# Cross-attention scores of all four batches moved in front of the first row maxima, with bias and scaling on ScalarE

### What does this kernel compute?

```python
def xattn(teacher_logits, teacher_features, Wq, bq, Wk, bk):
    query = einsum('bnc,dc->bnd', teacher_features, Wq) + bq     # (4, 256, 128)
    key = einsum('bnc,dc->bnd', teacher_features, Wk) + bk
    energy = einsum('bnd,bmd->bnm', query, key)                  # (4, 256, 256)
    attention = softmax(energy, axis=-1)
    return einsum('bln,bmn->blm', teacher_logits, attention)
x = layernorm(x + self_attn(x, wq, wk, wv, wo))    # 32 heads of 8, 8 key heads, causal
x = layernorm(x + xattn(x, ctx_1024, Wq, bq, Wk, bk))
x = layernorm(x + ffn(x, ...))                     # 8 experts, top 2, and a shared expert
```

### Which lines change?

All stages `xa_qk`, `xa_energy` and `xa_flip` (with their upper-case readers) leave the four bodies and go into `START`: between the first projection and the second, with the last transposition among the first maxima. The bias is added by ScalarE, not by VectorE; the scaling of the softmax rows too, while VectorE keeps the reciprocal. The transposed weights get one buffer per batch, not two in all. The weights, the bias and the context are loaded at the very start. The split of the router's weights becomes a stage of its own (`WR`). The positions of nearly all other stages are drawn anew, in the feed-forward steps too (`spread` of a step now follows the first product group of the next step).

```diff
 START = [
...
+    (4.618, "proj", 0, 0), (7.108, "turn_v", 0, 0), (11.705, "xa_qk", 0, 0), (19.433, "xa_energy", 0, 0),
+    (22.06, "xa_qk", 1, 0), (25.083, "PROJ", 0, 0), (26.221, "TURN_V", 0, 0), (26.248, "XA_QK", 0, 0),
+    (26.593, "XA_ENERGY", 0, 0), (29.621, "xa_energy", 1, 0), (30.433, "XA_QK", 1, 0), (31.59, "XA_SCALE", 0, 0),
+    (31.91, "XA_FLIP", 0, 0), (32.325, "xa_flip", 0, 0), (33.229, "XA_ENERGY", 1, 0), (33.484, "xa_qk", 2, 0),
+    (33.561, "XA_QK", 2, 0), (33.663, "XA_SCALE", 1, 0), (33.882, "XA_FLIP", 1, 0), (34.849, "XA_ENERGY", 2, 0),
+    (35.541, "xa_energy", 2, 0), (35.837, "xa_flip", 1, 0), (35.869, "XA_QK", 3, 0), (36.142, "BY_HALF", 0, 0),
+    (36.272, "xa_qk", 3, 0), (36.293, "xa_energy", 3, 0), (36.567, "XA_SCALE", 2, 0), (40.417, "XA_FLIP", 2, 0),
+    (42.022, "xa_flip", 2, 0), (42.475, "XA_ENERGY", 3, 0), (42.627, "proj", 1, 0), (44.084, "XA_SCALE", 3, 0),
+    (44.085, "PROJ", 1, 0), (44.969, "XA_FLIP", 3, 0), (55.873, "ROUTE", 0, 0), (61.188, "xa_flip", 3, 0),
...
 MX = [
...
+    [44.085, 55.414, 55.415, 55.416, 55.417, 55.823, 56.192, 56.631, 58.379, 64.732, 66.494, 67.507, 67.993,
...
 BODY_0 = [
-    (-26.757, "BY_HALF", 1, 0), (12.18, "XA_QK", 0, 0), (12.345, "xa_qk", 0, 0), (14.477, "times_v", 0, 0),
-    (15.797, "xa_energy", 0, 0), (16.798, "XA_ENERGY", 0, 0), (16.81, "MAX_PARTS", 1, 0), (17.42, "times_v", 0, 1),
...
 FFN = [
-    (0.153, "gate_up", 0, 0), (1.416, "gate_up", 0, 1), (2.626, "SILU", 0, 0), (2.93, "spread", 0, 0),
-    (3.14, "PROD", 0, 0), (4.885, "HID", 0, 0), (5.724, "HID_LO", 0, 0), (6.427, "HID_HI", 0, 0),
+    (0.153, "gate_up", 0, 0), (2.083, "gate_up", 0, 1), (2.626, "SILU", 0, 0), (3.14, "PROD", 0, 0),
+    (4.793, "spread", 0, 0), (4.885, "HID", 0, 0), (5.724, "HID_LO", 0, 0), (6.427, "HID_HI", 0, 0),
     (8.599, "down", 0, 0),
 ]
...
-        attT = [sb(f"attT{i}", [P, TC, T]) for i in range(2)]
+        attT = [sb(f"attT{i}", [P, TC, T]) for i in range(B)]
...
             load(wqkv_s[:], w_qkv, ld["wqkv"])
             load_xT(0)
+            load(xaw_s[:], xa_w, ld["xaw"])
+            load(xab_s[:], xa_b, ld["xab"])
+            load_ctxT(0)
...
             load_xT(1)
-            load(xaw_s[:], xa_w, ld["xaw"])
-            load(xab_s[:], xa_b, ld["xab"])
+            for a in range(1, B):
+                load_ctxT(a)
...
                 if b == 1:
-                    for a in range(B):
-                        load_ctxT(a)
...
+            def xa_qk(b, u):
+                act.wait_ge(xqk_done, b + 1)
+                if b == 0:
+                    act.wait_ge(ld["xab"], 16)
+                else:
+                    act.wait_ge(xen_done, b)
+                for j in range(2):
+                    nc.scalar.activation(xaqk[:, j, :], M0[:, j * T:(j + 1) * T], ACT.Identity,
+                                         bias=xab_s[:, j:j + 1]).then_inc(xqk_sb, 1)
+
+            def xa_scale(b, u):
+                act.wait_ge(xar_done, b + 1)
+                for r in range(TC):
+                    nc.scalar.activation(xae[:, r, :], xae[:, r, :], ACT.Copy, scale=xar[:, r:r + 1]).then_inc(xatt_done, 1)
+
...
-                if b >= 2:
-                    act.wait_ge(xm_done, b - 1)
-                copy(attT[b % 2][:, :, :].rearrange("p c t -> p (c t)"), M0[:, :]).then_inc(attT_done, 1)
+                copy(attT[b][:, :, :].rearrange("p c t -> p (c t)"), M0[:, :]).then_inc(attT_done, 1)
...
-                for j in range(2):
-                    ve.tensor_scalar(xaqk[:, j, :], M0[:, j * T:(j + 1) * T], xab_s[:, j:j + 1], None,
-                                     ALU.add).then_inc(xqk_sb, 1)
...
-                step(ve.reciprocal(xar[:], xal[:]))
-                settle()
-                for r in range(TC):
-                    ve.tensor_scalar(xae[:, r, :], xae[:, r, :], xar[:, r:r + 1], None, ALU.mult).then_inc(xatt_done, 1)
+                ve.reciprocal(xar[:], xal[:]).then_inc(xar_done, 1)
```

More of the change, by code:

```diff
@@ L115 @@
 MX = [
[8 rows of a table removed]
[8 rows of a table added]
 ]
 START = [
[L126 to L130, removed]
@@ L131 @@
-    (517.293, "fold", 3, 0),
+    (4.618, "proj", 0, 0), (7.108, "turn_v", 0, 0), (11.705, "xa_qk", 0, 0), (19.433, "xa_energy", 0, 0),
[3 more added lines that the diff above has]
+    (33.561, "XA_QK", 2, 0), (33.663, "XA_SCALE", 1, 0), (33.882, "XA_FLIP", 1, 0), (34.849, "XA_ENERGY", 2, 0),
@@ new lines @@
+    (35.541, "xa_energy", 2, 0), (35.837, "xa_flip", 1, 0), (35.869, "XA_QK", 3, 0), (36.142, "BY_HALF", 0, 0),
+    (36.272, "xa_qk", 3, 0), (36.293, "xa_energy", 3, 0), (36.567, "XA_SCALE", 2, 0), (40.417, "XA_FLIP", 2, 0),
+    (42.022, "xa_flip", 2, 0), (42.475, "XA_ENERGY", 3, 0), (42.627, "proj", 1, 0), (44.084, "XA_SCALE", 3, 0),
+    (44.085, "PROJ", 1, 0), (44.969, "XA_FLIP", 3, 0), (55.873, "ROUTE", 0, 0), (61.188, "xa_flip", 3, 0),
+    (67.346, "MAX_PARTS", 0, 0), (75.724, "route", 0, 0), (100.817, "WR", 0, 0), (103.24, "MAX_PARTS", 0, 1),
@@ L132 @@
+    (103.965, "route", 0, 1), (107.263, "ROUTE", 0, 1), (237.696, "ROWS_LG", 0, 0), (300.104, "fold", 0, 0),
+    (328.52, "ROWS_LG", 1, 0), (400.645, "fold", 1, 0), (505.762, "ROWS_LG", 2, 0), (507.859, "fold", 2, 0),
+    (515.106, "ROWS_LG", 3, 0), (515.913, "fold", 3, 0),
 ]
 BODY_0 = [
-    (-26.757, "BY_HALF", 1, 0), (12.18, "XA_QK", 0, 0), (12.345, "xa_qk", 0, 0), (14.477, "times_v", 0, 0),
-    (15.797, "xa_energy", 0, 0), (16.798, "XA_ENERGY", 0, 0), (16.81, "MAX_PARTS", 1, 0), (17.42, "times_v", 0, 1),
@@ L136 @@
[L136 to L139, removed]
+    (-43.829, "BY_HALF", 1, 0), (11.9, "times_v", 0, 0), (13.675, "times_v", 0, 1), (15.089, "turn_v", 1, 0),
+    (17.651, "TURN_V", 1, 0), (18.19, "MAX_PARTS", 1, 0), (18.493, "times_v", 0, 2), (19.04, "route", 1, 0),
@@ L140 @@
+    (19.059, "ROUTE", 1, 0), (21.184, "PROJ", 2, 0), (21.364, "TIMES_V", 0, 0), (21.984, "proj", 2, 0),
+    (88.775, "BY_HALF", 2, 0), (97.661, "WEIGHTS", 0, 0),
 ]
 BODY_1 = [
-    (-90.353, "TURN_GATE", -2, 0), (1.259, "turn", -1, 0), (1.574, "TURN", -1, 0), (2.463, "times_v", -1, 3),
-    (2.605, "TIMES_V", -1, 1), (2.706, "times_v", -1, 4), (2.784, "times_v", -1, 5), (6.254, "turn", -1, 1),
-    (6.346, "TURN", -1, 1), (8.743, "FLIP_Y", -1, 0), (9.574, "flip_y", -1, 0), (10.49, "wo", -1, 0),
@@ L145 @@
[L145 to L153, removed]
+    (-35.404, "turn", -1, 0), (-7.697, "TURN", -1, 0), (1.854, "times_v", -1, 3), (1.967, "times_v", -1, 4),
+    (3.04, "TURN_GATE", -2, 0), (3.064, "TIMES_V", -1, 1), (3.186, "times_v", -1, 5), (6.725, "TURN", -1, 1),
@@ new lines @@
+    (7.124, "turn", -1, 1), (9.174, "FLIP_Y", -1, 0), (10.248, "flip_y", -1, 0), (11.971, "wo", -1, 0),
+    (11.978, "NORM1", -1, 0), (12.174, "NORM1", -1, 1), (12.514, "TIMES_V", 0, 0), (12.605, "times_v", 0, 0),
+    (12.617, "times_v", 0, 1), (12.714, "times_v", 0, 2), (14.816, "flip_x1", -1, 0), (17.392, "FLIP_X1", -1, 0),
+    (18.867, "TURN_V", 1, 0), (18.873, "turn_v", 1, 0), (20.371, "ROUTE", 1, 0), (20.54, "MAX_PARTS", 1, 0),
+    (20.824, "NORM2", -1, 0), (20.934, "xm", -1, 0), (20.958, "route", 1, 0), (21.533, "NORM2", -1, 1),
@@ L154 @@
+    (21.625, "proj", 2, 0), (21.686, "PROJ", 2, 0), (22.394, "WEIGHTS", 0, 0), (22.656, "FLIP_X2", -1, 0),
+    (39.651, "BY_HALF", 2, 0), (42.446, "LOGITS", -1, 0), (43.503, "SCORES", -1, 0), (43.91, "GATES", -1, 0),
+    (100.017, "flip_x2", -1, 0), (100.053, "logits", -1, 0), (119.149, "turn_gate", -2, 0),
 ]
 BODY_2 = [
-    (-77.252, "times_v", -1, 3), (-44.377, "times_v", -1, 4), (1.059, "turn", -1, 0), (1.156, "times_v", -1, 5),
-    (2.375, "TIMES_V", -1, 1), (3.399, "TURN", -1, 0), (5.566, "TURN_GATE", -2, 0), (5.803, "TURN", -1, 1),
@@ L158 @@
[L158 to L167, removed]
+    (-77.922, "times_v", -1, 3), (0.033, "times_v", -1, 4), (0.487, "TIMES_V", -1, 1), (1.233, "times_v", -1, 5),
@@ new lines @@
+    (2.958, "TURN", -1, 0), (4.292, "turn", -1, 0), (6.886, "TURN", -1, 1), (8.688, "turn", -1, 1),
+    (9.72, "TURN_GATE", -2, 0), (11, "turn_gate", -2, 0), (11, "flip_y", -1, 0), (11.013, "wo", -1, 0),
[3 rows of a table added]
+    (21.847, "NORM2", -1, 1), (22.282, "route", 1, 0), (22.513, "TURN_V", 1, 0), (22.735, "ROUTE", 1, 0),
+    (25.692, "WEIGHTS", 0, 0), (26.72, "FLIP_X2", -1, 0), (36.517, "LOGITS", -1, 0), (39.169, "turn_v", 1, 0),
+    (39.702, "SCORES", -1, 0), (40.092, "GATES", -1, 0), (76.992, "flip_x2", -1, 0), (88.073, "logits", -1, 0),
@@ L168 @@
+    (110.138, "proj", 2, 0), (204.668, "PROJ", 2, 0),
 ]
 BODY_3 = [
[L170 to L173, removed]
@@ L174 @@
-    (15.819, "XA_QK", 0, 0), (15.904, "NORM1", -1, 0), (16.378, "XA_ENERGY", 0, 0), (16.637, "NORM1", -1, 1),
-    (17.177, "times_v", 0, 1), (17.588, "times_v", 0, 2), (19.101, "XA_SCALE", 0, 0), (19.338, "xa_flip", 0, 0),
-    (20.42, "XA_FLIP", 0, 0), (21.13, "TIMES_V", 0, 0),
+    (-58.463, "TURN", -1, 0), (-57.961, "times_v", -1, 3), (-13.502, "times_v", -1, 4), (1.321, "times_v", -1, 5),
```

(55 more changed lines are left out.)

### What did one profiled run look like?

One profiled execution on the slowest core, in us unless ns is written; L12 is line 12 of the kernel. 1 busy time (PEld: TensorE's weight loads), 2 busy tenths in 40 slices (PEclk: granted clock), 3 DMA queues, 4 the chain that ended last, 5 costly groups with the idle time before them and its releaser, 6 DMA issues. The chain is left out here.

```text
span 323.2 us, 4513 instructions
## 1 busy us (share of the span) xinstructions
PE 283.8 (88%) x1568; PEld 184.7 (57%) x1570; DVE 193.7 (60%) x451; ACT 124.9 (39%) x239; POOL 116.6 (36%) x127
## 2 busy tenths in 40 slices
PE   8586599879987799789989989999999999999990
PEld 4432234437453354416348777878878878887870
DVE  5479589358988889763625885633334333232476
ACT  3100166755563644656763613522221221222220
POOL 6000043523324333353540443135765543322341
PEclk9799689999999999979999999999999999999997
DMA  5549200230002400010001011001223000000002
GB/s 145 158 131 312 53 3 0 67 112 2 0 0 66 122 0 2 1 54 4 0 0 51 10 39 51 1 2 49 58 90 97 0 2 1 0 2 0 1 32 97
DMA packets 11630, 14.68 MB, mean 45 GB/s; under 512 B 2125, under 2 KB 9021, under 8 KB 11480
## 3 DMA queue, kind: packets, MB, share of 16 engines
q1 hardware_dynamic: 10888, 13.74, 14.2%
q10 hardware_dynamic: 720, 0.66, 0.7%
HBM read 9.17 MB, written 1.05 MB: 32 GB/s over the span
## 5 line engine op out<-in xcount | busy, mean ns | idle before, releaser
L1261 POOL TENSOR_SCALAR_AFFINE_SELECT probs<-probs 128x512 f32<-128x512 f32 x64 | 40.6, 639 | 99.5 <-ACT probs L863 99.5
L863 ACT ACTIVATE probs<-bank 128x512 f32<-128x512 f32 x96 | 54.8, 599 | 42.4 <-PE bank L603 41.0
L1279 POOL TENSOR_TENSOR h_lo<-hid,h_hi 128x512 fp32r<-128x512 f32 (+1 forms) x28 | 36.3, 1295 | 64.6 <-ACT h_hi L815 64.6
L1003 DVE TENSOR_REDUCE negmax<-bank 128x2 f32<-128x384 f32 (+3 forms) x88 | 52.6, 639 | 9.7 <-PE bank L576 8.9
L925 ACT ACTIVATE sg<-bank 128x512 f32<-128x512 f32 (+1 forms) x28 | 16.7, 597 | 82.1 <-PE bank L773 82.1
L1203 DVE TENSOR_TENSOR gu<-bank,sg 128x512 f32<-128x512 f32 (+1 forms) x28 | 19.3, 690 | 45.3 <-PE bank L773 27.5
L603 PE MATMUL bank<-QT,KZ 128*128 128x512 bf16 x96 | 35.4, 407 | 5.0 <-DMA QT<-mrow 2.8
L773 PE MATMUL bank<-x2T_hi,w_hi 128*128 128x512 f32 (+1 forms) x112 | 38.1, 421 | 0.0
L773 PE MATMUL bank<-x2T_lo,w_hi 128*128 128x512 f32 (+1 forms) x112 | 35.1, 394 | 0.0
L773 PE MATMUL bank<-x2T_hi,w_lo 128*128 128x512 f32 (+1 forms) x112 | 35.0, 393 | 0.0
L576 PE MATMUL bank<-KZ,QT 128*128 128x128 bf16 (+3 forms) x128 | 32.3, 310 | 0.0
(11 more groups left out here) (123 smaller groups left out, 406.7 us busy)
## 6 DMA issues: line engine op xcount, KB each, us to landing
w_in<-w_ffn SPq DMA_DIRECT2D x14, 384.0 KB, 3.0
QT<-part_q SPq DMA_DIRECT2D x19, 128.0 KB, 2.4
xT_s<-x_T SPq DMA_DIRECT2D x4, 256.0 KB, 3.2
x_s<-x_tok SPq DMA_DIRECT2D x1, 1024.0 KB, 9.2
out<-x_s SPq DMA_DIRECT2D x4, 256.0 KB, 2.0
KD<-part_k SPq DMA_DIRECT2D x24, 32.0 KB, 1.9
QT<-part_q ACTq DMA_DIRECT2D x5, 128.0 KB
ctxT_s<-ctx_T SPq DMA_DIRECT2D x4, 128.0 KB, 3.1
```

The source lines that it names most:

```text
L863: nc.scalar.activation(probs[:, slot % RING, k, :], ST[n % 2][:, :], ACT.Exp, scale=SCALE).then_inc(exp_done, 1)
L1003: ve.tensor_reduce(negmax[:, i, :, p:p + per].rearrange("p a n -> p n a"), o, AX_X, ALU.max, negate=True).then_inc(max_done, 1)
L1261: gp.affine_select(out=t, in_=t, compare_op=ALU.is_ge, fill=0.0, base=0, pattern=[[0, REP], [1, P]], channel_multiplier=-1).then_inc(causa ...
L1279: gp.tensor_tensor(h_lo[n % 2][0:fn, :], hid[n % 2][0:fn, :], h_hi[n % 2][0:fn, :].bitcast(F32), ALU.subtract).then_inc(hlo_done, 1)
```

### What were the times without the change?

| | |
|---|---|
| median of 3 runs | 324.42 us (324.19 to 324.8) |
| the profiled execution | 325.14 us, span 323.2 us |
| busy in the span | PE 283.8 us (88%), DVE 193.7 us (60%), ACT 124.9 us (39%), POOL 116.6 us (36%) |
| start of the span to the first score product | 36.68 us |
| largest shares of the chain that ended last | PE bank L773 22%, PE bank L801 12% (feed-forward) |

### Faster or slower?

The edit cost 4.3% of the run time.

The changed kernel takes 338.38 us against 324.31 us in the same session, a ratio of 1.043 (1.038 to 1.048): about 14 us slower. Its profiled execution took 337.76 us with a span of 335.9 us, against 325.14 us and 323.2 us, so 12.7 us of span are to be explained. One of its four executions ran at a lower mean clock (0.933 against 0.951 to 0.968) and is left out of the ratio.

A forecast was written before the change was run, and what follows sets the result against it. The prediction took TensorE as nearly the limit in the bodies and a barely overlapping chain in front. Front plus 13.5 us, bodies minus 11 us and clock plus 1 us made plus 3.5 us: 328 us, range 320 to 335 us.

The forecast's parts named there:

- What the bodies give back: Bodies of the four batches: about 10 us less TensorE work and a few shorter waits, minus 11 us.
- What the front costs: Ahead of the first score product: second projection and maxima 15.5 us later, context loads give back 2 us, net plus 13.5 us.
- the chain of the four batches: In front: one batch at a time in M0 and M1, little overlap, about 4.5 us a batch.
- The 1 us that I had added for the clock: In front: TensorE's clock may sink in the gaps there, plus 1 us.
- most of it on ScalarE: In the front's chain: most of each batch's about 4.5 us was said to lie on ScalarE.
- The context loads: In front: context loads no longer stand ahead of the maxima's own transfer, which gives back 2 us.
- The feed-forward steps: Behind the bodies: the feed-forward keeps TensorE full either way, so no change in time.
- The way to the other side: Bodies also lose much of TensorE's idle time in batch tails, give 18 us; kernel ends at 320 us; faster 0.28.

### Why the direction was right and the time was not

**Main cause.** Where they now stand, the scores of all four batches cost 18.9 us of span, because the second projection and everything behind it wait for them; in the old bodies this work had cost 3.3 us. The changed kernel without this work has a span of 317.0 us, with it 335.9 us; the kernel before without it 319.9 us, with it 323.2 us. Of the 18.9 us, 17.9 us are there when the first score product starts (51.64 us with the work, 33.70 us without). The newly drawn order with its early loads gives back 319.9 - 317.0 = 2.9 us. So the difference of the spans, 12.7 us, splits into 18.9 - 3.3 - 2.9 us. Each span is that of one execution. (The timed runs, taken in two sessions, give 1.043 against 0.977 of the kernel before for the changed kernel with and without this work, some 21 us, with about 3 us of uncertainty; in the old bodies the work cost 1.4 to 5.9 us by them.) The old order with nothing but the scores, their engines and the loads moved takes 337.83 us, as the changed kernel does, so the new order is not to blame.

**What the bodies give back: the step that failed.** I took 11 us off the bodies, from about 10 us of TensorE work in them and some waits, because TensorE is busy there most of the time. They gave 3.4 us between the first score product and the first feed-forward product. The step that failed is to take TensorE's work for time of the kernel. The work itself was sized about right: its own records in the old bodies make 10.9 us (queries and keys 4.2, energies 4.2, transpositions 2.5 us). But with all of it left out TensorE's busy time fell by only 283.8 - 277.0 = 6.8 us, and the span by only 3.3 us. (Records of neighbouring products overlap, by group they add up to some 149 us in 116.5 us of busy time, so not all of a group comes off the total.) TensorE's idle time in the bodies rose instead, from 16.0 to 19.3 us after the move: freed TensorE time became waiting. With the scores merely left out of the old order its waits there for the exponentials rose from 2.0 to 3.9 us and those for the row maxima from 1.4 to 3.4 us, and the bodies took 129.4 us with TensorE busy for 109.68 us. After the move it was 129.1 and 109.77 us.

**What the front costs.** I said that the chain of the four batches takes 4.5 us each, that the second projection comes near 28 us and not at 12.11 us, that the maxima come 15.5 us later and the first score product 13.5 us later. Measured: 4.4 us each, 30.79 us, 17.3 us later (19.91 to 37.18 us) and 15.0 us later (36.68 to 51.64 us). (From 12.11 to 28 us is 15.9 us, so the sum was a little off by itself.) The mechanism held, and the term was 1.5 us short. The first batch started at 10.92 us and had the longer round: its four energy passes took 2.07 us and the query and key passes behind them 1.70 us, those of the next round 1.13 and 1.10 us, which makes 1.5 us. The granted clock was a mean of 0.56 of 2.4 GHz from 14.0 to 17.7 us and 1.00 from there to 31 us, so these two groups ran mostly at the lower of the two levels, 1.2 GHz. TensorE had waited 1.63 and 2.03 us just before. The 1 us that I had added for the clock belongs here.

**Which step makes the chain long.** I had put most of it on ScalarE. The trace does not bear this out. ScalarE's rows over one round:

```profile
20.38 0.60 ACT L816 ACTIVATE attT<-bank 128x512 f32<-128x512 f32 x1 [0.86 <-PE bank L640]
...
22.26 0.84 ACT L912 ACTIVATE xaqk<-bank,xab_s 128x256 f32<-128x256 f32 x2 [0.37 <-PE bank L723]
22.99 0.90 ACT L918 ACTIVATE xae<-xae,xar 128x256 f32<-128x256 f32 x2
24.75 0.60 ACT L816 ACTIVATE attT<-bank 128x512 f32<-128x512 f32 x1 [0.86 <-PE bank L640]
```

The copy of the first batch's transposed weights out of the shared bank `M0` starts at 20.38 us. The third batch's query and key passes need that bank and start at 21.12 us, their bias starts at 22.26 us and the energy passes at 23.15 us. Behind these in TensorE's order comes the second batch's transposition, into `M0` again, at 24.12 us, and its copy at 24.75 us. So 1.6 us of this round of 4.4 us lie on ScalarE (copy 0.74, bias 0.89 us, each up to the start of TensorE's next step) and 2.7 us on TensorE. The exponentials and the scaling do not lie on it: the scaling had ended at 23.89 us, before the transposition's turn came at 24.12 us. With bias and scaling back on VectorE the period stayed at 4.4 us and the first exponential at 52.03 us against 52.28 us; of the two exchanged steps only the bias lies on the round, and its two additions take 0.88 us on VectorE and 0.84 us on ScalarE.

From 9 to 31 us TensorE and ScalarE were each busy for 12.07 us of 22, VectorE for 6.32 us: the round is made of stages that wait for each other. With two pairs of banks, double buffers and an order that uses them, and bias and scaling on VectorE, the second projection came 3.3 us sooner than with bias and scaling on VectorE alone, and the span went from 333.8 to 331.2 us: a part of the front is waiting for the one pair of banks, the rest was not taken apart further. Mixing the chain with the first batch's maxima gained nothing (338.09 us), since TensorE then waits in the chain while maxima stand behind it. The Trainium skill says on the page "PSUM — Partial Sum Buffer", under "Engine vs sequencer instructions", that the queues of ScalarE and VectorE are strict first-in, first-out and that matrix products start and complete in program order. The trace agrees: no projection product started ahead of the waiting scores in front of it, and it began only when its last wait of 1.69 us ended.

**The context loads.** I gave 2 us for the transfer of the maxima no longer standing behind the context loads. From the first maximum to the first score product it is 16.8 us before and 14.5 us after, so 2.3 us: that term held. With the old order kept and only the scores, their engines and the loads moved it is 14.3 us, so the gain does not come from the new order.

**The rest.** The feed-forward steps were forecast level; from their first product to the end it is 154.0 us before and 155.1 us after. The way to the other side, bodies that give 18 us, did not come: they gave 3.4 us. With 15.0 us in place of 13.5 us in front, 3.4 us in place of 11 us in the bodies and 1.1 us behind, the three pieces add up to the 12.7 us of span. I forecast 3.5 us: the bodies' term is 7.6 us of the miss, the front's 1.5 us.

### What carries over to other kernels?

Before work is taken out of a busy stretch, leave it out altogether for one run: here an engine that was busy 88% of a stretch gave back, in time, half of what its busy time fell by, so the bodies could give no more than about 3.3 us. Work that fills gaps was nearly free where it stood, and it cost its full chain of waits where nothing else ran beside it. The price of that chain was the sum of its stages' latencies, 4.4 us a batch, with no engine busy for more than 55% of the stretch. An order drawn for one set of stages did not carry to another: with bias and scaling on ScalarE the scores cost some 24 us in the bodies of the new order, which was drawn without them there, and some 12 us in those of the old one (24.5 and 7.3 us by the spans of one execution each; the old order without the scores still has the late loads, which the other run has not).

### What did the runs show that I had not expected?

Moving two small steps from VectorE to ScalarE, at nearly the same places in the bodies, made the kernel 8 us slower (331.08 us, a ratio of 1.026), with early loads that should have helped. The steps themselves are nearly as long: two bias additions together 0.83 us on ScalarE and 0.88 us on VectorE, two scalings 0.92 against 0.62 us. What the trace shows is waiting: TensorE waited 3.5 us for the scaling, where it had waited 0.7 us before, and 2.0 us for the bias, where it had not waited. These 4.8 us more are most of the 5.4 us by which that execution is longer behind its first exponential (291.3 against 285.9 us). ScalarE also does the exponentials that TensorE waits for, and before the scaling it now waits for VectorE's reciprocal, 1.3 us in all. That the place in ScalarE's queue is the cause is read from these waits; no run changed the engines alone, without the loads. In front, where ScalarE has only the chain to do, the same exchange left the period at 4.4 us.
